# Flamingo block, feed-forward part: first chunk and last batch in halves, gate maxima by tile, last signed maximum deferred, sigmoid table loaded ahead

**Trace summary.** How to read it: one execution, slowest core, us unless ns; L and a number is a source line. 1 busy time by engine, 2 the same in 40 slices (tenths; PEclk the granted TensorE clock), 3 DMA queues, 4 the chain that set the end, 5 groups by cost and what they waited for, 6 DMA issues and landing times. The chain is left out here.

```text
span 623.0 us, 11662 instructions
## 1 busy us (share of the span) xinstructions
PE 565.0 (91%) x4315; PEld 338.5 (54%) x4315; DVE 488.8 (78%) x804; ACT 438.4 (70%) x630; POOL 206.7 (33%) x227
## 2 busy tenths in 40 slices
PE   2679999999999999999976999999999899949997
PEld 1345566566665666665445444434444344438886
DVE  5788889999999998998637389896888799954441
ACT  2337888677877787787756443429999998869860
POOL 4623346876665799753453000000000000010100
PEclk9889999999999999999999899999999999969999
DMA  6534244446434544333220000000000000023443
GB/s 183 137 86 136 80 127 139 122 138 169 142 103 120 146 136 114 119 104 88 86 81 36 1 0 1 0 1 0 1 1 1 1 0 1 0 68 103 136 136 102
DMA packets 42668, 48.98 MB, mean 79 GB/s; under 512 B 10420, under 2 KB 30260, under 8 KB 42612
## 3 DMA queue, kind: packets, MB, share of 16 engines
q1 hardware_dynamic: 40772, 43.38, 23.9%
q0 software_dynamic: 1408, 4.46, 2.6%
q10 hardware_dynamic: 432, 0.39, 0.3%
HBM read 24.32 MB, written 8.70 MB: 53 GB/s over the span
## 5 line engine op out<-in xcount | busy, mean ns | idle before, releaser
L872 DVE TENSOR_REDUCE negm<-s_ps 128x2 f32<-128x512 f32 x256 | 163.6, 682 | 25.2 <-PE s_ps L516 24.4
L695 ACT ACTIVATE pt<-st_ps 128x512 f32<-128x512 f32 x256 | 138.8, 596 | 54.6 <-PE st_ps L531 53.5
L1189 PE MATMUL pairs<-xq,wut 128*128 128x512 f16 x576 | 126.0, 379 | 6.5 <-DVE cmax L1456 3.4
L1189 PEld LDWEIGHTS pairs<-xq,wut 128*128 128x128 f16 x576 | 55.6, 98 | 77.0 <-DVE cmax L1456 7.3
L516 PE MATMUL s_ps<-kst,qst 96*128 96x256 f16 x512 | 81.1, 275 | 11.0 <-DVE negm L872 7.2
L531 PE MATMUL st_ps<-qst,kst 97*128 97x512 f16 x256 | 76.5, 379 | 1.0 <-ACT pt L695 0.6
L1563 POOL PARTITION_ALL_REDUCE vmax<-vmax x5 | 1.8, 371 | 203.5 <-DVE vmax L1411 129.8
L455 PE MATMUL pv_ps<-pt,vt 128*32 128x256 f32 x1024 | 68.5, 385 | 0.6 <-ACT pt L695 0.6
L1189 PE MATMUL pairs<-xq,wgt 128*128 128x512 f16 x288 | 65.1, 385 | 1.4 <-DVE xq L1407 1.3
L516 PEld LDWEIGHTS s_ps<-kst,qst 96*128 96x128 f16 x512 | 45.9, 98 | 33.6 <-DVE negm L872 23.3
L988 POOL TENSOR_SCALAR xn<-xt,mv,rstd 128x256 f32<-128x256 f32 x30 | 36.5, 1223 | 60.5 <-PE misc L591 60.3
(11 more groups left out here) (195 smaller groups left out, 1030.9 us busy)
## 6 DMA issues: line engine op xcount, KB each, us to landing
qst<-qk SPq DMA_DIRECT2D x96, 64.0 KB, 2.1
kst<-qk SPq DMA_DIRECT2D x45, 128.0 KB, 3.2
xt<-in_x SPq DMA_DIRECT2D x16, 256.0 KB, 4.2
ct<-in_ctx SPq DMA_DIRECT2D x16, 256.0 KB, 2.9
xr<-in_x SPq DMA_DIRECT2D x16, 256.0 KB, 3.8
out<-y SPq DMA_DIRECT2D x16, 256.0 KB, 3.7
lnall<-out POOLq DMA_DIRECT2D x8, 512.0 KB, 4.1
out<-lnall SPq DMA_DIRECT2D x16, 256.0 KB, 2.4
```

What stands on the lines that cost most here:

```text
L695: nc.scalar.activation(pt[:, (j // 2) % 2, j % 2, kt], st_ps[u % 3][:], ACT.Exp, scale=1.0 / (WS * WS * HD ** 0.5)).then_inc(exp_done, 1)
L872: nc.vector.tensor_reduce(negm[:, b % 2, tt, lo:lo + 5:4], s_ps[tt][:], AX.X, ALU.max, negate=True).then_inc(max_done, 1)
L1189: mm = nc.tensor.matmul(ps[:, p, k, :], w[:, a, dt, f * P:(f + 1) * P], xq[:, b, c, dt, :], start=n == 0, stop=n == len(terms) - 1)
```

**Timings so far.**

| what | value |
|---|---|
| median of 3 runs | 627.17 us (626.16 to 628.11) |
| the profiled execution's own time | 624.88 us |
| its span | 623.0 us |
| TensorE busy | 565.0 us (91%) |
| VectorE busy | 488.8 us (78%) |
| ScalarE busy | 438.4 us (70%) |

**Task.**

```python
def act_qdq(x):                       # one scale for the whole tensor
    qmax = 2.0 ** 15 - 1.0
    scale = jnp.maximum(jnp.max(jnp.abs(x)) / qmax, 1e-12)
    return jnp.clip(jnp.round(x / scale), -qmax - 1.0, qmax) * scale
def fixed_qdq_u16(x):
    return jnp.clip(jnp.round(x * 65536.0), 0.0, 65535.0) / 65536.0
def ffn(x, w_gate, w_up, w_down):     # x: 4096 x 256, w_gate and w_up: 768 x 256
    x = act_qdq(x)
    up = act_qdq(x @ lpbq_dequant(w_up).T)
    gate = act_qdq(x @ lpbq_dequant(w_gate).T)
    sig = fixed_qdq_u16(jax.nn.sigmoid(gate))
    gate = act_qdq(gate * sig)
    o = act_qdq(gate * up)
    return o @ lpbq_dequant(w_down).T
x = x + jnp.tanh(g_xattn) * attention(layernorm(x), ctx)
x = x + jnp.tanh(g_ffn) * ffn(layernorm(x), ...)
```

**Change tried.**

- First chunk: its integers, transposes, high and low parts go in two halves of 128 features, each half with a bank of its own, and the first tile's products take the terms in the order in which the halves arrive. The transposes of chunk 1 move behind that tile.
- Gate maxima: in chunks 0 to 6 the maximum and the negated minimum are taken tile by tile. In chunk 7 one maximum of absolute values is taken for each tile, which serves the scale; the signed maximum of chunk 7, which only the top level of the sigmoid needs, comes later, between the maxima of the first up products.
- A sigmoid of one element stands on ScalarE behind the last kept gate tile.
- The last batch: its second half goes to another bank, and residual and store go by halves of 128 tokens.

```diff
@@ TensorE
+            def first_turn():
+                for e in range(DT):
+                    pe.wait_ge(x_int, e + 1)
+                    bank = first_turned[e].bitcast(F16)
+                    for k in range(CB * KT):
+                        mm = nc.tensor.transpose(bank[:, k * P:(k + 1) * P],
+                                                 xi[:, 0, k // KT, k % KT, e * P:(e + 1) * P].bitcast(F16), ident[:])
+                    mm.then_inc(xt_turned, 1)
...
-            turn(0, 0)
-            turn(1, 1)
+            first_turn()
+
+            def first_gate():
+                pe.wait_ge(g_kept, 1)
+                for k in range(2):
+                    terms = [(a, 0, dt) for dt in range(DT) for a in range(2)] + [(0, 1, dt) for dt in range(DT)]
+                    for n, (a, b, dt) in enumerate(terms):
+                        if k == 0 and b == 0 and a == 0:
+                            pe.wait_ge(xt_high, dt + 1)
+                        if k == 0 and b == 1:
+                            pe.wait_ge(xt_low, dt + 1)
+                        mm = nc.tensor.matmul(ps[:, 0, k, :], wgt[:, a, dt, k * P:(k + 1) * P],
+                                              xq[:, b, 0, dt, :], start=n == 0, stop=n == len(terms) - 1)
+                mm.then_inc(g_done, 1)
...
                 for p in range(PR):
+                    if c == 0 and p == 0:
+                        first_gate()
+                        turn(1, 1)
+                        continue
@@ down products
-                            mm = nc.tensor.matmul(ps[:, 2 + d, b, tt * D:(tt + 1) * D], lh, wdt[:, h, f, :],
-                                                  start=n == 0, stop=n == len(terms) - 1)
+                            to = last_half if c == NC - 1 and b == CB - 1 and tt == KT - 1 else \
+                                ps[:, 2 + d, b, tt * D:(tt + 1) * D]
+                            mm = nc.tensor.matmul(to, lh, wdt[:, h, f, :], start=n == 0, stop=n == len(terms) - 1)
+                        if c == NC - 1 and b == CB - 1 and tt < KT - 1:
+                            mm.then_inc(d_done, 1)
@@ ScalarE
-            high(0, 0)
+            for e in range(DT):
+                act.wait_ge(xt_turned, e + 1)
+                nc.scalar.copy(xq[:, 0, 0, e], first_turned[e].bitcast(I16)[:, 0:CW]).then_inc(xt_high, 1)
...
             chunks(0, NC - 1, keep)
+            nc.scalar.activation(warm_s[:], t["tgf"][:], ACT.Sigmoid)
             act.wait_ge(chain, 2 + 3)
...
                 act.wait_ge(qg_done, c + 1)
+                if c == NC - 1:
+                    act.wait_ge(g_late, PR)
                 nc.scalar.activation(gb[:, c], ia[:, d], ACT.Sigmoid, scale=col(SG)).then_inc(sig_done, 1)
@@ VectorE
-            def both_ends(n, tile):
-                nc.vector.tensor_reduce(cmax[:, 0, n:n + 1], tile, AX.XY, ALU.max).then_inc(g_max, 1)
-                nc.vector.tensor_reduce(cmax[:, 0, ENDS + 1 + n:ENDS + 2 + n], tile, AX.XY, ALU.min, negate=True
+            def both_ends(c, p):
+                n = PR * c + p
+                tile = gate_tile(c, p)
+                nc.vector.tensor_reduce(gmax[:, PR + n:PR + n + 1], tile, AX.XY, ALU.max).then_inc(g_max, 1)
+                nc.vector.tensor_reduce(gmax[:, ZERO + 1 + n:ZERO + 2 + n], tile, AX.XY, ALU.min, negate=True
                                         ).then_inc(g_max, 1)
+            def either_end(p):
+                n = EARLY + p
+                nc.vector.tensor_reduce(gmax[:, ZERO + 1 + n:ZERO + 2 + n], gate_tile(NC - 1, p), AX.XY, ALU.max,
+                                        apply_absolute_value=True).then_inc(g_max, 1)
+            def late_end(p):
+                nc.vector.tensor_reduce(gmax[:, p:p + 1], gb[:, NC - 1, 2 * p:2 * p + 2], AX.XY, ALU.max
+                                        ).then_inc(g_late, 1)
...
-                if c < NC - 1:
-                    dve.wait_ge(g_kept, PR * c + PR + PR)
-                    both_ends(c, gb[:, c])
-                else:
-                    for p in range(PR):
-                        dve.wait_ge(g_kept, PR * c + p + 1 + PR)
-                        both_ends(c + p, gb[:, c, 2 * p:2 * p + 2])
+                for p in range(PR):
+                    if c < NC - 1:
+                        both_ends(c, p)
+                    else:
+                        either_end(p)
...
             for p in range(PR):
                 up_max(0, p)
+                late_end(p)
+            dve.wait_ge(g_late, PR)
+            nc.vector.tensor_reduce(vmax[:, 4, 0:1], gmax[:, 0:ZERO + 1], AX.X, ALU.max).then_inc(part_max, 1)
@@ residual (the store goes by the same halves)
+                    if c == NC - 1 and b == CB - 1:
+                        for tt in range(KT):
+                            if tt:
+                                dve.wait_ge(d_done, CB * c + b + 1 + 2 * CB + tt)
+                            half = yb[:, d, b, tt * D:(tt + 1) * D]
+                            nc.vector.scalar_tensor_tensor(out=half, in0=last_half if tt else ps[:, 2 + d, b, 0:D],
+                                                           scalar=col(KD), in1=half, op0=ALU.mult, op1=ALU.add
+                                                           ).then_inc(z_done, 1)
+                        continue
```

More of the change, by code:

```diff
@@ L1099, in feed_forward @@
         vmax = sb("vmax", [P, 5, 2], F32)
+        gmax = sb("gmax", [P, 2 * PR * NC + 1], F32)
         warm = sb("warm", [P, 1], F32)
+        warm_s = sb("warm_s", [P, 1], F32)
         top_i = sb("top_i", [P, 1], I16)
@@ L1128, in feed_forward @@
         g_max = sem("f_g_max")
+        g_late = sem("f_g_late")
         qg_done = sem("f_qg_done")
@@ L1167, in ahead @@
             return c + k < NC
+        last_half = ps[:, 0, 0, 0:D]
+        first_turned = (ps[:, 3, 0], ps[:, 2, 0])
         block = es.enter_context(nc.Block())
@@ L1172, in _ @@
         def _(pe):
+            def first_turn():
[6 more added lines that the diff above has]
+                    mm.then_inc(xt_turned, 1)
             def turn(c, d):
-                pe.wait_ge(x_int, c + 1)
+                pe.wait_ge(x_int, c + DT)
                 bank = ps[:, 3, d].bitcast(F16)
@@ L1191, in products @@
                 return mm
-            turn(0, 0)
-            turn(1, 1)
+            first_turn()
[11 more added lines that the diff above has]
+                mm.then_inc(g_done, 1)
             def gate(c, d):
-                pe.wait_ge(xt_low, c + 1)
-                if c and ahead(c, 2):
-                    turn(c + 2, d)
+                if c:
+                    pe.wait_ge(xt_low, c + DT)
+                    if ahead(c, 2):
+                        turn(c + 2, d)
                 for p in range(PR):
+                    if c == 0 and p == 0:
+                        first_gate()
+                        turn(1, 1)
+                        continue
                     if c == 0 and p == 1:
@@ L1256, in high @@
             def high(c, d):
-                act.wait_ge(xt_turned, c + 1)
+                act.wait_ge(xt_turned, c + DT)
                 nc.scalar.copy(xq[:, 0, c], ps[:, 3, d].bitcast(I16).rearrange("p (e w) -> p e w", e=DT)
                                ).then_inc(xt_high, 1)
-            high(0, 0)
+            for e in range(DT):
+                act.wait_ge(xt_turned, e + 1)
+                nc.scalar.copy(xq[:, 0, 0, e], first_turned[e].bitcast(I16)[:, 0:CW]).then_inc(xt_high, 1)
             def keep(c, d):
@@ L1402, in integers, with first_integers, first_low @@
                                         col(KX), None, ALU.mult).then_inc(x_int, 1)
+            def first_integers(e):
+                nc.vector.tensor_scalar(
+                    xi[:, 0, :, :, e * P:(e + 1) * P],
+                    words[:, 0:CB].rearrange("p b (t e) -> p b t e", t=KT)[:, :, :, e * P:(e + 1) * P],
+                    col(KX), None, ALU.mult).then_inc(x_int, 1)
+            def first_low(e):
+                dve.wait_ge(xt_high, e + 1)
+                nc.vector.tensor_tensor(xq[:, 1, 0, e], first_turned[e].bitcast(I16)[:, 0:CW], xq[:, 0, 0, e],
+                                        ALU.subtract).then_inc(xt_low, 1)
             def low(c, d):
-                dve.wait_ge(xt_high, c + 1)
+                dve.wait_ge(xt_high, c + DT)
                 nc.vector.tensor_tensor(xq[:, 1, c], ps[:, 3, d].bitcast(I16).rearrange("p (e w) -> p e w", e=DT),
@@ L1411, in whole, with gate_tile @@
                 nc.vector.tensor_reduce(vmax[:, i, 0:1], cmax[:, i, 0:width], AX.X, ALU.max).then_inc(part_max, 1)
-            integers(0, 0)
+            for e in range(DT):
+                first_integers(e)
             integers(1, 1)
+            for e in range(DT):
+                first_low(e)
             units_of(UX, VX, SX, 1.0 / FS)
-            low(0, 0)
-            dve.wait_ge(xt_turned, 1)
+            dve.wait_ge(xt_turned, DT)
             integers(2, 0)
-            ENDS = NC - 1 + PR
-            def both_ends(n, tile):
```

(40 more changed lines are left out.)

**Predicted.** It took the feed-forward part for a serial relay, VectorE's maxima ending stage 1 and ScalarE alone pacing stage 2. Savings of 1.4 + 2.3 + 4.0 + 1.3 + 0.5 = 9.5 us gave 617.7 us, range 615.6 to 620.4.

**After the run.** New time over old: 0.9845, so faster.

The changed kernel takes 617.88 us (median of 4 runs, 616.58 to 619.16) against 626.66 us before (4 runs, 625.86 to 628.11): ratio 0.9845, 95% interval 0.9813 to 0.9876, 8.8 us less. The profiled execution has a span of 614.7 us against 623.0.

The account below looks back on a forecast made before the run.

Parts of the forecast that it names:

- Waits inside stage 1: Inside stage 1: TensorE's waits for low parts and integers queued behind two whole-chunk reductions should go, about 2.3 us in all.
- The tail of stage 1: End of stage 1: one reduction of 1.13 us follows the last kept tile instead of a backlog, saving 4.0 us.
- The deferred maxima: Stage 2: the three deferred maxima fall where VectorE waits for the first up products, and cost nothing.
- The table load: Between first gate integers and first sigmoid: the load of 1.28 us moves into ScalarE's idle time, saving 1.3 us.
- The end: End of the kernel: half the last residual takes about 0.4 us instead of 0.75, smaller store lands sooner; 0.5 us saved.
- The first chunk: Start of feed-forward: first products begin 2.0 us earlier in halves, less 0.6 us for chunk 1's transposes; 1.4 us saved.
- The strongest way to slower: First two chunks: TensorE holds the lower clock, 72 products cost 15 us more, kernel takes 633 us; slower given 0.02.

**Why the prediction was right, and where a term was off.**

**The main cause.** The kernel got 8.8 us shorter in the medians (8.3 us between the two profiles), and 6.7 of them come from one part: VectorE takes the gate maxima tile by tile, with one absolute maximum a tile in the last chunk and the signed one deferred. With that part alone put into the kernel before, two stretches shrank, from the end of chunk 0's gate products to the copy of the last gate tile from 59.49 to 56.66 us, and from there to the first gate integers from 7.67 to 3.77 us; with that part alone taken out of the changed kernel they went back to 59.49 and 7.67 us. All eight traces (the kernels before and after and six variants) have one pair or the other (the second is 4.89 us where nothing is deferred), and the maxima decide which. The granted clock of TensorE was 1.00 from 360 to 412 us in both kernels, so the clock has no part in it.

**Waits inside stage 1, forecast 2.3 us, measured 2.83.** Right in mechanism. Two whole-chunk reductions in a row, 3.35 and 3.26 us, kept VectorE from the low part and the integers of chunks ahead, and TensorE stood still for them. The tile-wise reductions cover the same elements (six of them, 1.13 us apart, take 6.8 us a chunk where the two took 6.6), but they start while the chunk is still being computed. TensorE's idle time in front of such waits adds up to 2.1 us in the kernel before and to nothing in the changed one; the work behind a wait ran longer as well (eight transposes 0.61 us against 0.45, one chunk's 36 products 7.96 against 7.77). I added up single waits and came out half a microsecond short; the stretch from boundary to boundary gives the whole.

**The tail of stage 1 (last kept gate tile to first gate integers), forecast 4.0 us, measured 3.9.** Right. 2.8 us are the backlog that goes, since with both reductions by tile in the last chunk the tail was 4.89 us; 1.1 us is the second reduction, deferred.

**The deferred maxima cost nothing, as forecast.** From the first sigmoid to the first down product it took 129.01 us in the changed kernel, and 129.02 both before and in the changed kernel with nothing deferred. In the changed kernel's timeline two of them (L1497) lie between the maxima of the first up products (L1526), where VectorE waits for TensorE anyway:

```profile
415.50 1.21 DVE L1497 TENSOR_REDUCE gmax<-gb 128x1 f32<-128x1024 f32 x1
416.93 1.22 DVE L1526 TENSOR_REDUCE cmax<-pairs 128x1 f32<-128x1024 f32 x1 [0.22 <-PE pairs L1205]
...
418.07 1.21 DVE L1497 TENSOR_REDUCE gmax<-gb 128x1 f32<-128x1024 f32 x1
```

**The table load, forecast 1.3 us, measured 1.27,** and 1.28 with the one-element sigmoid added alone. The load stood on ScalarE's path in stage 2, which is ScalarE's alone, so it counted in full. The Trainium skill, page "ScalarE: Activation LUTs", section "What ACT_TABLE_LOAD costs", gives about 1283 ns for the load and some 1380 ns more for a drain with each switch. The trace agrees with the first number (1.28 us); the second is not on this path: before the change the load began 0.02 us after the end of the gate integers (421.38 + 2.85 to 424.25), and the sigmoid followed it at once.

**The end, forecast 0.5 us, measured 0.54.** Half of the last residual takes 0.48 us instead of 0.75, and from the last residual to the end of the span it is 2.64 us instead of 3.18.

**The first chunk, forecast 1.4 us: this term was mis-sized.** The step took the earlier start of the first products at its face, 2.0 us less 0.6 for the transposes of chunk 1 in their stream. They did start earlier, 1.92 us after the first integers instead of 3.67. But in both kernels TensorE ran at the lower of its two clocks, 1.2 GHz (granted clock 0.50), for all of the time that was gained. At that clock the first twelve products take 5.30 us, as with the first chunk put back whole, where they ran at 0.50 throughout; before the change they took 4.18 us, because the clock rose within them, at about 347.3 us (window of 0.5 us; the last three figures are the granted clock, the DMA share and GB/s):

```profile
347.00:347.50 0.50, 0.50 (x3) 0.19 (x2) 0.00 (x0) 0.00 (x0) 0.00 (x0) 0.70 0.00 0
```

The 1.75 us gained at half speed are worth half, 0.9 us, and the transposes take 0.45 us of that. It measured 0.60 us, of which 0.4 belong to the halves; the rest is a clock that rose 0.3 us sooner after the first integers. Where the clock rose 6.9 us after them, the products ended 13.63 us after them with the chunk whole (only the maxima changed in the kernel before) and 13.20 us with halves (only first chunk and last batch in halves).

**A term that the sum did not have.** From the first down product to the last residual the changed kernel took 65.93 us, against 65.26 before, with the same work. TensorE had been idle for 8.4 us ahead of that stage in both. The stage starts at the lower clock, and the rise came 4.4 us after its first product before and 5.9 us after it in the changed kernel, whose windows there are:

```profile
551.50:552.00 0.50, 0.50 (x4) 0.36 (x3) 0.16 (x1) 0.50 (x1) 0.00 (x0) 0.50 0.00 0
552.00:552.50 0.50, 0.50 (x7) 0.41 (x5) 0.00 (x0) 0.47 (x2) 0.00 (x0) 0.99 0.00 0
```

Half of 1.5 us is 0.74 us; the halved last residual, which starts 0.07 us sooner, makes it the 0.67 that went. It is no effect of the change. The rise came 2.8 to 5.9 us after the stage's first product in the eight traces, and in each the stretch is 63.0 or 63.1 us plus half of that distance: with the whole-chunk maxima put back into the changed kernel 2.8 and 64.44 us, with the table alone loaded ahead in the kernel before 3.6 and 64.90. One execution can win or lose there what the smaller parts of the change bring.

**The strongest way to slower did not come.** It had TensorE hold the lower clock through two chunks, for 633 us. The granted clock was 1.00 again 6.3 us after the first integers, while the twelve products of the first tile were still running.

**The number, and luck in it.** Of the terms, 1.4 was 0.8 too large and 2.3 was 0.5 too small; with the 0.67 us of the clock and 0.19 us of attention they make the 9.5 us of the forecast into the 8.3 us between the profiles. That 617.7 us lies so near the measured 617.88 is in part luck: the two wrong sizes pull against each other, and the gain in the medians was 8.8 us, not 9.5, from a kernel before whose median had itself come down from 627.17 us (three runs) to 626.66 (four).

**Left open.** With the first chunk whole the clock rose 6.6, 6.9, 8.9 and 9.4 us after the first integers, with halves 6.3, 6.8, 6.9 and 6.9. Of the two late rises one followed a late fall of the clock and the other a longer stretch at the lower clock; nothing here shows that halves prevent either. The halves may make a late rise rarer, which would be worth up to 1.5 us in the executions that have one; four traces of each are too few to say so. Nor is the surplus explained by which the kernel with the maxima alone lay 9.2 us, and not 6.7, under the runs of before on its chip; its interval reaches down to 7.4. It is not that kernel's alone: the three variants of the changed kernel on that chip (maxima by whole chunks, nothing deferred, first chunk whole) lie 3.9, 10.1 and 9.1 us under before in the medians, each more than its parts are worth in the traces. That points to the 13 runs of before there (626.62 to 633.19 us), for which there is no trace; the cause stays open.

**What to carry to other kernels.**

Where an engine reduces whole blocks in order with small operations that another engine waits for, cut the reduction to the size of the tiles as they arrive: the work is nearly the same, but the backlog at the end of the stage and the waits inside it go together. Just before a global maximum, ask what the next step needs of it: one absolute maximum may do, and the rest can be taken later, where the engine waits anyway. And price an earlier start of TensorE work that runs at the lower clock at the rate of that clock; here 1.75 us were worth 0.9 before the cost of rearranging was paid.

**What the runs showed of the hardware that was not expected.**

The rise of TensorE's clock does not sit at a fixed distance from the work. At the start of the feed-forward part, behind 2.0 to 2.3 us in which TensorE was idle, it came from 6.3 to 9.4 us after the first integers in eight executions, and, behind 8.4 us of idle time, 2.8 to 5.9 us after the first down product. With the table alone loaded ahead, the 16 first transposes ran at full clock (1.00 from 342.0 to 343.5 us), yet the clock was 0.50 when the products began at 344.7 and rose only at about 350.4:

```profile
343.50:344.00 0.50, 0.05 (x1) 0.00 (x0) 0.03 (x1) 0.50 (x2) 0.00 (x0) 0.53 0.00 0
...
350.00:350.50 0.50, 0.50 (x9) 0.50 (x7) 0.00 (x0) 0.44 (x1) 0.00 (x0) 0.64 0.00 0
```

The Trainium skill, page "TensorE: Matmul & The Clock Gate", section "What's actually happening", says that the gate's timing runs free of the kernel, so that the moment of the change differs from run to run by about 0.5 us either way. The traces agree that it moves, but by up to 3.1 us from one execution to another for nearly the same work, and the measurement decides.

The length of the lower clock scatters far less than its place. Read from such windows, it lasted 6.8 us in ten of the sixteen stretches (eight traces, two stages) and 10.2 us in the other six. So the rise at 350.4 us above was late because the clock had fallen late, at 343.5 us; the one of the changed kernel with the first chunk whole, 9.4 us after the first integers, ended a stretch of 10.2 us.

A fixed pattern of waits, on the other hand, repeats to a hundredth of a microsecond: 59.49 us in all four traces with whole-chunk maxima and 56.66 us in all four without. Stretches between rows separate a part of 0.4 us where medians, with 2 us of scatter among four runs, do not.
